# Output stage of a first attention rewritten in groups, with weight sums and a weight fold moved to other passes

**Profiler page.** How to read it: one execution, slowest core, us unless ns; L and a number is a source line. 1 busy time by engine, 2 the same in 40 slices (tenths; PEclk the granted TensorE clock), 3 DMA queues, 4 the chain that set the end, 5 groups by cost and what they waited for, 6 DMA issues and landing times. The chain is left out here.

```text
span 1166.1 us, 20601 instructions
## 1 busy us (share of the span) xinstructions
PE 763.5 (65%) x6943; PEld 543.8 (47%) x6944; DVE 739.8 (63%) x1416; ACT 610.3 (52%) x1125; POOL 347.5 (30%) x259
## 2 busy tenths in 40 slices
PE   3086577554198402117999948883777597899994
PEld 1054344222176301117998634431445356788873
DVE  2007989999689688883454326694887985344431
ACT  1023500699787565514555417952984661566652
POOL 6700063000000000004777542376000201377662
PEclk9565855555588755558999967955556799899998
DMA  3000211000064273823343353572000761233331
GB/s 94 10 1 1 44 44 34 14 21 7 10 237 142 96 263 135 293 89 71 58 61 52 45 150 149 193 287 97 2 1 1 254 248 44 42 53 55 50 49 17
DMA packets 57522, 102.43 MB, mean 88 GB/s; under 512 B 9138, under 2 KB 39166, under 8 KB 57450
## 3 DMA queue, kind: packets, MB, share of 16 engines
q1 hardware_dynamic: 41066, 84.93, 21.1%
q0 software_dynamic: 16384, 16.53, 9.4%
HBM read 74.15 MB, written 27.13 MB: 87 GB/s over the span
## 5 line engine op out<-in xcount | busy, mean ns | idle before, releaser
L1773 PE MATMUL m_pu<-m_xgT,m_w 128*128 128x256 f16 (+1 forms) x1380 | 156.7, 262 | 5.8 <-DVE m_xgT L1880 2.9
L1773 PEld LDWEIGHTS m_pu<-m_xgT,m_w 128*128 x1380 | 127.3, 99 | 30.0 <-issue 9.5
L717 PE MATMUL a_pp<-a_room 16*128 16x256 bf16 x384 | 90.0, 412 | 71.2 <-DVE a_v L817 43.1
L1792 PE MATMUL m_py<-m_w,m_hT 128*128 x1404 | 128.3, 247 | 0.9 <-DVE m_yo L1898 0.7
L1792 PEld LDWEIGHTS m_py<-m_w,m_hT 128*128 128x128 f16 x1404 | 109.0, 97 | 11.9 <-issue 2.0
L1880 DVE COPY m_xgT<-m_px 128x768 f16<-128x768 f16 (+1 forms) x46 | 22.9, 497 | 141.8 <-PE m_px L1763 133.3
L1849 ACT ACTIVATE m_pu<-m_pu,m_b,m_unit 128x256 f32<-128x256 f32 (+1 forms) x138 | 63.8, 508 | 75.7 <-PE m_pu L1773 71.6
L717 PEld LDWEIGHTS a_pp<-a_room 16*128 16x128 bf16 x384 | 48.3, 136 | 112.6 <-DVE a_v L817 53.6
L1888 DVE SCALAR_TENSOR_TENSOR m_hT<-m_pu,m_unit,m_hT 128x512 f16<-128x512 f32 (+1 forms) x138 | 86.3, 664 | 20.9 <-ACT m_hT L1842 19.2
L805 ACT ACTIVATE a_ex<-a_v,a_nb 128x256 bf16<-128x256 f16 x192 | 94.3, 493 | 7.3 <-DVE a_nb L829 7.3
L1733 POOL DMA_INDIRECT m_xg<-xn_d,m_token x70 | 69.8, 998 | 41.5 <-PE m_px L1763 21.4
(11 more groups left out here) (402 smaller groups left out, 1667.5 us busy)
## 6 DMA issues: line engine op xcount, KB each, us to landing
a_room<-in_m_w SPq DMA_DIRECT2D x12, 768.0 KB, 4.4
a_room<-in_m_w SPq DMA_DIRECT2D x12, 576.0 KB, 5.2
m_stage<-in_m_w SPq DMA_DIRECT2D x8, 768.0 KB, 6.1
hv_raw<-in_m_w SPq DMA_DIRECT2D x8, 768.0 KB
w1h_d<-hv_parts SPq DMA_DIRECT2D x8, 768.0 KB, 4.0
m_w<-w1h_d SPq DMA_DIRECT2D x8, 768.0 KB, 8.7
m_stage<-in_m_w SPq DMA_DIRECT2D x8, 576.0 KB, 6.7
hv_raw<-in_m_w SPq DMA_DIRECT2D x8, 576.0 KB
```

What stands on the lines that cost most here:

```text
L717: last = nc.tensor.matmul(pp[:, n % 2, j, qt * S:(qt + 1) * S], qkb[:, k % 2, h, qt * P:(qt + 1) * P], qkb[:, k % 2, H + h, :], start=True ...
L1773: last = nc.tensor.matmul(pu[:, u, q // 2, (q % 2) * w:(q % 2 + 1) * w], w1e[:, wpart, tail * FF + q * P:tail * FF + (q + 1) * P], xgT[:, ...
L1792: last = nc.tensor.matmul(py[:, j * D:(j + 1) * D], hT[:, u, hpart, q * w + j * P:q * w + (j + 1) * P], w2e[:, wpart, q * D:(q + 1) * D], ...
```

**Timings so far.**

- time, median of 3 runs (lowest to highest): 1167.6 us (1164.84 to 1172.09)
- the profiled execution's own time: 1167.9 us
- its span in the profile: 1166.1 us
- busy: TensorE matmul, VectorE, ScalarE, GpSimd: 763.5, 739.8, 610.3, 347.5 us
- VectorE's first instruction of the output stage: at 392.38 us
- its rounding of the context (two instructions over all rows): 1.82 and 1.76 us
- the weight sums' maximum and scales at its tail, on VectorE: 447.12 to 448.53 us
- last row of the first experts added to HBM, issue: at 681.20 us, 1.55 us long
- first instruction of the second attention: at 692.05 us

**Computes.**

```python
ctx = fake_quant(attention_weights @ v)           # 2048 tokens x 192
y   = x_normed + fake_quant(ctx @ fake_quant(w_out).T)
r   = (y - mean(y, axis=tokens)) / sqrt(var(y, axis=tokens) + 1e-5)   # per feature, over all tokens
h   = h + fake_quant(r)
```

**Modification.**

- The output stage rounds the context in four groups of rows; TensorE turns and projects a group as soon as it is rounded, and VectorE takes over half of the copies of the turned context.
- The half of the features that VectorE scaled and rounded along with the other is scaled and rounded by ScalarE. The addition of `xnT` also gives the sums over tokens (`accum_out`), and ScalarE gives the sums of squared distances from the mean (`ACT.Square` with `accum_out`); the statistics instructions go.
- The normalised values are no longer written. The largest distance from the mean times the reciprocal of the standard deviation gives the maximum, and both factors go into one scale at the rounding. That is split by tokens: the first half of the tokens on VectorE, the second on ScalarE. Turning back starts with the first half. Rows are added to `h` two tiles at a time.
- The sums of the second layer's expert weights move from the output stage into the maxima pass.
- The fold of the second attention's weights, with its scale and its split, moves from the start of that attention to the end of the first experts' pass (`Folded`).
- After the first attention and after the first experts there is no clearing of semaphores with a barrier: `close` sets them aside, and `retire` clears them ahead of a later block.

```diff
+    def close(self):
+        self.done, self.sems = self.sems, []
+    def retire(self):
+        self.nc.clear_and_free_semaphores(self.done)
+        self.done = []
...
                     c.sem(f"a0m_{n}") for n in ("scored", "read", "chain", "peaked", "reduced", "xrounded"))
+                spare = v16[:].rearrange("p b h k s -> p (b h k s)").bitcast(F32)
+                weigher = Weigher(c, a, "a0n", 2, 4, s2, places=[spare[:, 2 * FF * n:2 * FF * (n + 1)]
+                                                                 for n in range(4)])
                 with nc.Block() as block:
...
                     def _(sp):
+                        weigher.load(sp, 0, 2)
                         for k in range(2, B + 2):
                             sp.wait_ge(scored, 3 * (k - 1))
                             load_heads(sp, k)
+                            weigher.load(sp, 2 * (k - 1), min(2 * k, 2 * E))
+                    @block.scalar
+                    def _(act):
+                        for n in range(2 * E):
+                            weigher.total(act, n)
                     @block.gpsimd
...
+                        weigher.reduce(pool)
                         pool.wait_ge(peaked, 1)
                         pool.partition_all_reduce(peak[:, 5:6], top[:, 5:6], P, RMAX).then_inc(reduced, 1)
...
                             dve.wait_ge(scored, n + 1)
                             v.tensor_reduce(mxs[:, n:n + 1], pp[:, n % 2], AX.XY, ALU.max,
                                             apply_absolute_value=True).then_inc(read, 1)
+                            if n == TILES - 2:
+                                weigher.offer(dve)
                         dve.wait_ge(read, TILES)
                         v.tensor_reduce(top[:, 5:6], mxs[:], AX.X, ALU.max).then_inc(peaked, 1)
+                        weigher.scales(dve, link)
...
+                spare = v16[0:DC].rearrange("p b h k s -> p (b h k s)").bitcast(F32)
+                dy = spare[:, 0:2 * T].rearrange("p (k t) -> p k t", k=2)
+                squares = spare[:, 2 * T:3 * T]
...
                     @block.tensor
                     def _(pe):
-                        pe.wait_ge(rounded, 1)
-                        for g in range(4):
+                        def turn_context(g):
+                            pe.wait_ge(rounded, g + 1)
                             if g >= 2:
...
-                        pe.wait_ge(rdone, 1)
-                        pe.wait_ge(lifted, 2)
+                        turn_context(0)
+                        turn_context(1)
+                        project(0)
+                        turn_context(2)
+                        project(1)
+                        turn_context(3)
+                        project(2)
+                        project(3)
                         for g in range(4):
-                            if g >= 2:
-                                pe.wait_ge(added, 4 * (g - 1))
+                            if g < 2:
+                                pe.wait_ge(rdone, 1)
+                            else:
+                                pe.wait_ge(raised, 3)
+                                pe.wait_ge(added, 2 * (g - 1))
...
-                        for g in range(4):
-                            act.wait_ge(turned, g + 1)
-                            act.activation(cT[:, :, g * 512:(g + 1) * 512],
-                                           pb[0:DC, g % 2, :].rearrange("p (k t) -> p k t", k=2), ACT.Copy)\
-                               .then_inc(kept, 1)
-                        for b in range(8):
+                        def keep(b):
                             act.wait_ge(multiplied, b + 1)
...
-                        for n in range(8):
-                            weigher.total(act, n)
...
+                        for g in range(2):
+                            act.wait_ge(turned, g + 1)
+                            act.activation(cT[:, :, g * 512:(g + 1) * 512],
+                                           pb[0:DC, g, :].rearrange("p (k t) -> p k t", k=2), ACT.Copy)\
+                               .then_inc(kept, 1)
+                        for b in range(8):
+                            keep(b)
+                        act.wait_ge(scaled, 1)
+                        act.activation(y[:, 1], y[:, 1], ACT.Identity, bias=magic[:, 0:1],
+                                       scale=col["f_y"][0:DC]).then_inc(lifted, 1)
+                        act.wait_ge(lifted, 1)
+                        act.activation(y[:, 1], y[:, 1], ACT.Identity, bias=magic[:, 1:2]).then_inc(lifted, 1)
+                        for k in range(2):
+                            act.wait_ge(middled, k + 1)
+                            act.wait_ge(squared, k)
+                            act.activation(squares, y[:, k], ACT.Square, bias=mean[:, 1, k:k + 1],
+                                           accum_out=sq[:, k:k + 1]).then_inc(squared, 1)
                         act.wait_ge(spread, 1)
...
                         act.wait_ge(inverted, 1)
...
+                        for k in range(2):
+                            act.activation(dy[:, k, EARLY:T], dy[:, k, EARLY:T], ACT.Identity, bias=magic[:, 0:1],
+                                           scale=rt[:, k:k + 1]).then_inc(raised, 1)
+                        act.wait_ge(raised, 2)
+                        act.activation(ri[:, :, EARLY:T], dy[:, :, EARLY:T], ACT.Identity, bias=magic[:, 1:2])\
+                           .then_inc(raised, 1)
...
-                        link(v.tensor_scalar(ctx0[:], ctx0[:], col["f_c"], MAGIC, ALU.mult, ALU.add))
-                        v.tensor_scalar(ci[:], ctx0[:], MAGIC, None, ALU.subtract).then_inc(rounded, 1)
-                        for b in range(8):
+                        for g in range(4):
+                            group = slice(4 * g, 4 * g + 4)
+                            link(v.tensor_scalar(ctx0[:, group], ctx0[:, group], col["f_c"], MAGIC, ALU.mult, ALU.add))
+                            v.tensor_scalar(ci[:, group], ctx0[:, group], MAGIC, None, ALU.subtract)\
+                             .then_inc(rounded, 1)
+                        def y_peak(b):
                             dve.wait_ge(ykept, b + 1)
-                            last = v.tensor_reduce(mx[0:DC, b:b + 1], y[:, b % 2, (b // 2) * 512:(b // 2 + 1) * 512],
+                            return v.tensor_reduce(mx[0:DC, b:b + 1], y[:, b % 2, (b // 2) * 512:(b // 2 + 1) * 512],
                                                    AX.X, ALU.max, apply_absolute_value=True)
+                        for g in range(2, 4):
+                            dve.wait_ge(turned, g + 1)
+                            v.tensor_copy(cT[:, :, g * 512:(g + 1) * 512],
+                                          pb[0:DC, g % 2, :].rearrange("p (k t) -> p k t", k=2)).then_inc(taken, 1)
+                            y_peak(2 * g - 4)
+                            y_peak(2 * g - 3)
+                        for b in range(4, 8):
+                            last = y_peak(b)
                         link(last)
...
-                        link(v.tensor_tensor(col["f_y"], col["f_y"], col["u_y"], ALU.mult))
-                        link(v.tensor_scalar(y[:], y[:], col["f_y"][0:DC], MAGIC, ALU.mult, ALU.add))
-                        link(v.tensor_scalar(y[:], y[:], MAGIC, col["s_y"][0:DC], ALU.subtract, ALU.mult))
-                        link(v.tensor_tensor(y[:], y[:], xnT[:], ALU.add))
+                        v.tensor_tensor(col["f_y"], col["f_y"], col["u_y"], ALU.mult).then_inc(scaled, 1)
+                        dve.wait_ge(scaled, 1)
+                        link(v.tensor_scalar(y[:, 0], y[:, 0], col["f_y"][0:DC], MAGIC, ALU.mult, ALU.add))
+                        link(v.tensor_scalar(y[:, 0], y[:, 0], MAGIC, None, ALU.subtract))
                         for k in range(2):
-                            for n in range(4):
-                                last = v.bn_stats(st[:, k, n, :], y[:, k, n * 512:(n + 1) * 512])
+                            if k:
+                                dve.wait_ge(lifted, 2)
+                            v.scalar_tensor_tensor(y[:, k], y[:, k], col["s_y"][0:DC], xnT[:, k], ALU.mult, ALU.add,
+                                                   accum_out=rsums[:, k:k + 1]).then_inc(summed, 1)
+                            dve.wait_ge(summed, k + 1)
+                            v.tensor_scalar(mean[:, 0, k:k + 1], rsums[:, k:k + 1], 1.0 / T, None, ALU.mult)
+                            v.tensor_scalar(mean[:, 1, k:k + 1], rsums[:, k:k + 1], -1.0 / T, None, ALU.mult)\
+                             .then_inc(middled, 1)
+                        for k in range(2):
+                            dve.wait_ge(middled, k + 1)
+                            last = v.tensor_scalar(dy[:, k], y[:, k], mean[:, 0, k:k + 1], None, ALU.subtract)
                         link(last)
                         for k in range(2):
```

(172 more changed lines are left out.)

159 lines of the change are left out of this document (72 added, 87 removed).

**Forecast.** It took the changed stretches as chains where VectorE works or waits for one other engine. Its terms, 2 + 6.6 + 2.5 + 2.4 + 8.5 - 2, gave 20 us saved and 1147.5 us, range 1137 to 1158 us.

**Effect.** Run time went down by 1.6%.

The changed kernel takes 1151.35 us (median of 10 runs, 1147.95 to 1154.66), the kernel before 1171.46 us on the same chip (10 runs, 1164.84 to 1174.55). The ratio is 0.984 with a 95% interval of 0.9817 to 0.9864: 1.6% faster. The profiled execution has a span of 1149.8 us, 16.3 us less than the 1166.1 us before. The medians differ by 20.1 us, so 3.8 us of that are in no stretch of the two traces: the profiled execution of the kernel before took 1167.9 us, 3.6 us under that kernel's median here. From the page of the changed kernel: the span, the busy times, and the group of the maxima pass that answers to the earlier trace rows.

The account below looks back on a forecast made before the run.

Parts of the forecast that it names:

- Earlier peaks of the projection: Output stage: TensorE and ScalarE start earlier with groups, but VectorE gets two copies; 2 us saved.
- The normalising pass and its maximum gone: Output stage: normalising instructions (2.60 us) and the maximum over both halves (4.42 us) go, small products cost 0.4 us; 6.6 us saved.
- nothing there: Output stage: difference, two maxima and addition with sums last about as long as the rounding and statistics they replace; no gain.
- Turning back by halves and adding by pairs: Output stage: rounding half the tokens on VectorE starts turning back about 1.5 us sooner; pairs save 1 us more.
- Tail and barrier: Ahead of the experts' first instruction: barrier gone, about 1 us; scales of the weight sums leave the tail, 1.4 us.
- The second attention: Its start: statistics 6 to 8 us sooner, once `h` has landed; statistics to first projection 9.8 us, not 11.5; together 8.5 us.
- The maxima pass: VectorE's pass of 52.8 us takes on the loads and a wait for the last sum; 2 us lost.
- The rival: Maxima pass: 16 weight loads delay heads some 3 us in each of 8 batches, costing 24 us; 1172 us; slower: 3%.

**Why the prediction was right.**

The forecast was 1147.5 us with a range of 1137 to 1158 us, a gain of 20 us summed from its terms; measured are 1151.35 us and a ratio of 0.984. The medians of the two kernels on one chip differ by 20.1 us, but that this meets the forecast so closely is luck in part: in one trace of each kernel the span fell by 16.3 us, one term of the sum was 1.9 us too large, and 2.1 us were lost where no term stood.

The main cause: VectorE's chain in the first attention's output stage became 13.44 us shorter, from 57.89 to 44.45 us, and the largest piece of that is 6.61 us between the rounding of the projection and the scale of the result (22.68 to 16.07 us), where statistics and half of the first rounding left VectorE for ScalarE. With the statistics alone put back on VectorE that stretch grew by 5.04 us; the rest of the 6.61 us, which the lines give to the half of the roundings that ScalarE took, was not put back by itself (with statistics and normalising pass both back the stretch is 20.79 us, still 1.9 us short of the 22.68 us before). The second cause is the fold of the second attention's weights, which had stood ahead of that attention's statistics: with it alone put back there, the stretch from the load of `h` to the first projection grew by 6.06 us, of the 6.63 us that the change had gained. The other parts of the 13.44 us, the projection by groups, the turning back by halves and the additions by pairs, were not undone alone: their sizes below are differences of two traces.

Point by point:

- **Earlier peaks of the projection, 2 us:** the forecast let VectorE find the maxima of the projection sooner, since TensorE starts on the first group of rows. The stretch from the rounding of the context to the last peak fell by 2.08 us in the profiled execution. It ranged from 11.70 to 13.14 us among the seven kernels with the new code, against 14.44 us in the one trace before, so the gain is known as 1.3 to 2.7 us.
- **The normalising pass and its maximum gone, 6.6 us; the rest at equal cost:** the forecast let these two go and counted the subtraction, the new maxima and the addition with sums as equal to the rounding and statistics that they replace. The sum is right, 6.61 us, since it counts the same instructions, and the reading of it is wrong. No pass went: before, VectorE normalised in 2.60 us and took a maximum in 4.42 us; now it subtracts in 2.47 us and takes two maxima in 4.47 us. What went is 4.84 + 0.38 us of statistics and half of two roundings of 2.35 us each; the sums in the addition and small products took back about 1 us. With the normalising pass alone put back, VectorE's work stayed nearly the same and the stretch grew by 3.02 us, as waiting for ScalarE's squares and for the table of the square root. With the statistics put back as well it cost nothing more: 20.79 us for this stretch, against 21.11 us with the statistics alone. So putting the scale into a later product is worth something only because it lets VectorE work while ScalarE finds the deviation. The forecast's "nothing there", for the statistics and what replaces them, hid the real saving in an equal sum.
- **Turning back by halves and adding by pairs, 2.5 us:** 2.25 us, of which 1.26 us lie from the scale to the first addition, and 0.99 us lie over the additions (9.44 to 8.45 us, from the first addition to the last statistics). The addition's wait for the turned rows fell from 2.57 to 0.92 us.
- **Tail and barrier, 2.4 us:** 1.4 us were forecast for the scales of the weight sums and 1 us for the barrier. From the last statistics to the experts 3.07 us before, 0.55 us now, so 2.52 us. With clearing and barrier put back the gap ahead of the experts was 1.77 us in place of 0.54, so the barrier is 1.23 us of it.
- **The second attention, 8.5 us:** 6.63 us. That the fold stood ahead of the statistics is right; what the statistics wait for without it is not. They were to start once `h` had landed, taken as 4.2 to 6.2 us behind the issue of its load (689 to 691 us against 684.83 us); they start 6.57 us behind it. The first of the four loads, all that the first statistics read, had landed 3.4 us behind its issue, and the timeline names the end of the experts' block as what released VectorE (5.53 us idle until `PEq L1791`). What that block's end waits for stays open. The way from the statistics to the projection fell by 1.16 us, not 1.7 us.
- **The maxima pass, 2 us lost:** 1.66 us lost, 1.38 us of it VectorE's wait for the last sum. The rival, that the weight loads would hold back the heads, did not come about: VectorE's idle time ahead of its maxima is 1.8 us, as before. But the forecast read this term as a cost with a gain of 1.4 us at the tail against it. With the sums alone put back into the output stage, most of them behind ScalarE's last rounding, that stage grew by 15.19 us (0.78 us of it at the projection) while the maxima pass gave 1.67 us back. So beside its new share of the chain ScalarE had no room for most of the sums, in that placing; a better one was not tried.
- **What the forecast left out:** by the same stretches the terms give 2.08 + 6.61 + 2.25 + 2.52 + 6.63 - 1.66 = 18.4 us. Another 2.1 us were lost in stretches that no term named: 1.29 us ahead of the first maximum and 1.40 us in the experts, with 0.58 us gained elsewhere. They are not shown to be costs of the change: the kernel with statistics and normalising pass put back and the one with the weight sums put back had 234.53 and 234.54 us in the experts, against 234.56 us before.

**What to carry to other kernels.**

Where one engine carries a chain, count what it still does after the change, pass by pass; a pass that only changes its name saves nothing, and work that moves to an engine beside it saves nearly its full length as long as that engine is free (statistics of 4.84 + 0.38 us were worth 5.04 us here). Free it first: here the weight sums left ScalarE's queue for a pass in which it was idle, at a cost of 1.66 us there. And weight preparation that waits for no data of its stage can go into the tail of the stage before, where the engines sit behind a last DMA; here it cost nothing there that the traces show.

**What the runs showed of the hardware.**

- A sum that comes with an elementwise instruction is nearly free on VectorE: the fused multiplication and addition of 96x2048 took 2.34 to 2.35 us with the sum and 2.33 to 2.35 us without it, and reading the sum 0.08 us. One source from SBUF took 1.28 us for as many elements. The Trainium skill ("Vector Engine (DVE) Microarchitecture Reference", section "Points that are easy to get wrong") says that this form of instruction runs at half its throughput with two sources from SBUF that are not bf16; the 2.35 us beside 1.28 us fit that, though no run here has the form with bf16 sources to compare.
- Loading ScalarE's table for the square root took 1.28 us in each profile, and in the kernel with the normalising pass put back it stood on the chain: the accumulator's read ended at 417.73 us, the load ran from 417.75 to 419.03 us, and the square root began at 419.05 us. The Trainium skill ("ScalarE: Activation LUTs", section "What ACT_TABLE_LOAD costs") gives about 1283 ns for the load and another 1380 ns for a drain at each switch. The load agrees; no drain is to be seen between these rows.
- TensorE's granted clock does not rise at the same place in each execution. These rows of two kernels with the same code in this stretch (stretch, length, busy time of each engine, granted clock, DMA) begin 4 to 5 us behind TensorE's first transposition of the stage, first with the statistics put back, then with the normalising pass put back:

```profile
400.00:403.00 3.00, 3.00 (x18) 2.10 (x17) 1.87 (x3) 1.41 (x3) 0.00 (x0) 0.50 0.00 0
```

```profile
400.00:404.00 4.00, 3.44 (x24) 1.76 (x21) 3.77 (x7) 3.10 (x7) 0.00 (x0) 1.00 0.00 0
```

  The first is at 0.50 (1.2 GHz), the second at 1.00 (2.4 GHz), though TensorE had been idle for 6.09 us ahead of that transposition in both; the way to the projection's peak was 13.13 and 11.74 us. In the changed kernel it is at 0.50 up to 402 us, 4.7 us behind the transposition, and at 1.00 from 403 us, and the same way took 12.36 us. A difference of 1 us between two such stages is no sign of the edit.
- The second attention's engines start 6.5 to 6.6 us behind the issue of the load of `h`, in the changed kernel with the fold (last copy ended at 676.3 us, start at 681.8) as with the fold put back. The four loads landed 3.4 to 5.7 us behind their own issues, the first at about 678.7 us, so this wait is not for the first rows. What ends it stays open.
